# Scores ahead of the turned probabilities, a four-buffer gather and a feed-forward in three bfloat16 parts

## What was changed

Four things change. In `window_attention` TensorE's order within a unit becomes scores, first map (layer 1 only), turns, other maps. In `gather_windows` the orders have four buffers, the three bfloat16 parts are made on ScalarE, VectorE and GpSimd in turn, and matmuls read them where they lie. In `feed_forward` the activations are split in three bfloat16 parts and multiplied with the unscaled bfloat16 weights, three matmuls for one; the scales are applied to the results. The blocks that scaled the weights on GpSimd go, and the scales are loaded and turned in the sorting block.

```diff
@@ window_attention, tensor @@
             def unit(n, slot, half, scores_ahead=True, map_ahead=True):
+                if scores_ahead:
+                    make_scores(slot, (half + 2) * 64, n + 1, n + 3)
+                if map_ahead and MAPS == 4:
+                    make_map(1 - slot, 0, (half + (slot + 1)) * 64, n * MAPS + (MAPS - 1))
                 turn_probs(slot, 0, n * 2 + 1, n * 2 + 1)
                 turn_probs(slot, 1, n * 2 + 2, n * 2 + 2)
-                if map_ahead and MAPS == 4:
-                    make_map(1 - slot, 0, (half + (slot + 1)) * 64, n * MAPS + (MAPS - 1))
-                if scores_ahead:
-                    make_scores(slot, (half + 2) * 64, n + 1, n + 3)
                 if map_ahead:
                     for k in ((1, 2) if MAPS == 4 else (0, 1)):
                         make_map(1 - slot, k, (half + (slot + 1)) * 64, n * MAPS + (MAPS + k - 1))
@@ gather_windows @@
-        by_point = sb("by_point", [P, 4, B, 3, C], BF16)
-        ordered = sb("ordered", [P, 2, METHODS, N], F16)
-        parts = sb("parts", [P, 2, 4, 3, C], BF16)
+        by_point = sb("by_point", [P, 3, 4, B, C], BF16)
+        ordered = sb("ordered", [P, ORDERS, METHODS, N], F16)      # ORDERS = 4
...
+            for b in range(2, B):
+                if b >= ORDERS:
+                    sp.wait_ge(hot_ready, 4 * (b - ORDERS + 1))
+                load_orders(b)
...
+                nc.gpsimd.tensor_tensor(tile_part(2, t), rest[:, t], tile_part(1, t), ALU.subtract).then_inc(split_ready, 1)
...
+            make_hot(0)
+            take_left(0)
+            make_hot(1)
+            for t in range(1, RT):
+                take_left(t)
+            for b in range(2, B):
+                make_hot(b)
...
-                                                   parts[:, half, c, s, :], hot[:, half, c, perm[place], :],
+                                                   by_point[:, s, c, b, :], hot[:, b % 2, c, perm[place], :],
...
+            take_high(0)                      # ScalarE, ahead of its copies
+            for t in range(1, RT):
+                take_high(t)
+                take_middle(t - 1)
+            take_middle(RT - 1)
@@ mix_features and batch_attention, gpsimd @@
-            for c in range(H // P):
-                nc.gpsimd.tensor_tensor(g["gateW"][:, c], g["gateT"][:, c], gate_scale[:], ALU.mult)
...
-                nc.gpsimd.tensor_tensor(g["upW"][:, c], g["upT"][:, c], up_scale[:], ALU.mult)
...
-                nc.gpsimd.tensor_tensor(g["downW"][:, c], g["downT"][:, c], down_scale[:], ALU.mult)
@@ feed_forward @@
-                        ins = nc.tensor.matmul(banks[:, bank, :], w[:, c, f * P:(f + 1) * P], normedT[:, c, :],
-                                               start=(c == 0), stop=(c == HC - 1))
+                        for part in range(3):
+                            ins = nc.tensor.matmul(banks[:, bank, :], w[:, c, f * P:(f + 1) * P], normedT[:, part, c, :],
+                                                   start=(c == 0 and part == 0), stop=(c == HC - 1 and part == 2))
...
+                    for part in range(3):
+                        ins = nc.tensor.matmul(banks[:, t, :], hidden_parts[:, part, f, t * P:(t + 1) * P],
+                                               g["downT"][:, f, :], start=(f == 0 and part == 0),
+                                               stop=(f == FC - 1 and part == 2))
...
+                nc.scalar.activation(hidden_parts[:, 0, f, :], hidden[:, f % 2], ACT.Copy).then_inc(high_ready, 1)
+                act.wait_ge(rest_ready, f + 1)
+                nc.scalar.activation(hidden_parts[:, 1, f, :], hidden_rest[:, f % 2], ACT.Copy).then_inc(middle_ready, 1)
...
+                nc.gpsimd.tensor_tensor(hidden_rest[:, f % 2], hidden[:, f % 2], hidden_parts[:, 0, f, :], ALU.subtract)
...
+                vec.tensor_tensor(hidden_parts[:, 2, f, :], hidden_rest[:, f % 2], hidden_parts[:, 1, f, :],
+                                  ALU.subtract).then_inc(parts_ready, 1)
...
-                vec.tensor_tensor(result[:, t, :], banks[:, t, :], x2[:, t, :], ALU.add).then_inc(result_ready, 1)
+                link(vec.tensor_tensor(result[:, t, :], banks[:, t, :], g["down_scales"][:], ALU.mult))
+                vec.tensor_tensor(result[:, t, :], result[:, t, :], x2[:, t, :], ALU.add).then_inc(result_ready, 1)
```

More of the change, by code:

```diff
@@ L48 @@
 ROWS_TAIL = 16
+ORDERS = 4
 UNIT = STRIPS * POINTS
@@ L216, in _ @@
             sp.dma_start(rows[:], x_in.rearrange("(t q) c n -> (q c) t n", q=BPT)).then_inc(x_loaded, 16)
+            for i, name in enumerate(("gate", "up")):
+                sp.dma_start(scale_rows[:, i, :], g[name + "_scale"].rearrange("(f p) -> f p", p=P))\
+                    .then_inc(scales_in, 16)
+            row = g["down_scale"]
+            sp.dma_start(g["down_scales"][:], bass.AP(row.tensor, row.offset, [[0, P], [1, H]])).then_inc(scales_in, 16)
             gather_keys(sp, 0)
@@ L277, in _ @@
                 ins.then_inc(turned_ready, 1)
+            pe.wait_ge(scales_in, 48)
+            for i in range(2):
+                ins = nc.tensor.transpose(scales_turned[:, i, :], scale_rows[:, i, :],
+                                          g["ident"][0:FF // P, 0:FF // P])
+            ins.then_inc(scales_ready, 1)
         @block.vector
@@ L452, in gather_windows @@
         rows_in = [sem(f"rows_in{t}") for t in range(RT)]
-        turned_ready, step = sem("turned_ready"), sem("split_step")
-        split_ready = sem("split_ready")
-        order_in = [sem("order_in0"), sem("order_in1")]
+        turned_ready, high_ready, left_ready = sem("turned_ready"), sem("high_ready"), sem("left_ready")
+        middle_ready, split_ready = sem("middle_ready"), sem("split_ready")
+        order_in = [sem(f"order_in{i}") for i in range(ORDERS)]
         hot_ready, products_ready, gathered_ready = sem("hot_ready"), sem("products_ready"), sem("gathered_ready")
@@ L459, in gather_windows, with tile_part, turned_tile @@
         block = ctx.enter_context(nc.Block())
+        def tile_part(s, t):
+            return by_point[:, s, :, t * BPT:(t + 1) * BPT, :].rearrange("p c q f -> p c (q f)")
+        def turned_tile(t):
+            return turned[:, t, :].rearrange("p (c f) -> p c f", c=4)
         @block.sync
@@ L466, in load_rows, with load_orders, _ @@
                         .then_inc(rows_in[t], 16)
-            def load_orders(b, parity):
+            def load_orders(b):
                 src = bass.AP(orders.tensor, orders.offset + b * N, [[0, P], [B * N, METHODS], [1, N]])
-                sp.dma_start(ordered[:, parity], src).then_inc(order_in[parity], 16)
-            load_orders(0, 0)
+                sp.dma_start(ordered[:, b % ORDERS], src).then_inc(order_in[b % ORDERS], 16)
+            load_orders(0)
             load_rows(0)
-            load_orders(1, 1)
+            load_orders(1)
             for t in range(1, RT):
                 load_rows(t)
[L477 to L480, removed]
+            for b in range(2, B):
+                if b >= ORDERS:
+                    sp.wait_ge(hot_ready, 4 * (b - ORDERS + 1))
+                load_orders(b)
+        @block.gpsimd
+        def _(pool):
+            for t in range(RT):
+                pool.wait_ge(middle_ready, t + 1)
+                nc.gpsimd.tensor_tensor(tile_part(2, t), rest[:, t], tile_part(1, t), ALU.subtract).then_inc(split_ready, 1)
         @block.vector
@@ L484, in _, with make_hot @@
             vec = nc.vector
[L485 to L493, removed]
+            def make_hot(b):
+                if b >= 2:
+                    dve.wait_ge(products_ready, b - 1)
+                dve.wait_ge(order_in[b % ORDERS], 16 * (b // ORDERS + 1))
                 for c in range(4):
-                    vec.tensor_scalar(hot[:, half, c], ordered[:, half], g["point"][:, c:c + 1], None,
+                    vec.tensor_scalar(hot[:, b % 2, c], ordered[:, b % ORDERS], g["point"][:, c:c + 1], None,
@@ L496, in make_hot @@
                                       ALU.is_equal).then_inc(hot_ready, 1)
[L498 to L542, removed]
+            def take_left(t):
+                dve.wait_ge(high_ready, t + 1)
+                vec.tensor_tensor(rest[:, t], turned_tile(t), tile_part(0, t), ALU.subtract).then_inc(left_ready, 1)
@@ L558, in _, with one_batch @@
                 ins.then_inc(turned_ready, 1)
-            def one_batch(b, half):
-                pe.wait_ge(hot_ready, b * 5 + 5)
+            def one_batch(b):
+                pe.wait_ge(hot_ready, 4 * (b + 1))
+                pe.wait_ge(split_ready, b // BPT + 1)
                 for c in range(4):
@@ L563, in one_batch @@
                         for place in range(METHODS):
-                            ins = nc.tensor.matmul(products[32 * place:32 * place + 32, half, :],
-                                                   parts[:, half, c, s, :], hot[:, half, c, perm[place], :],
```

(78 more changed lines are left out.)

52 lines of the change are left out of this document (26 added, 26 removed).

## The computation

```python
x = x + xattn(ctx_4096, layernorm(x), W_lin1, b_lin1, W_lin2, b_lin2, W_conv1, W_conv2, W_conv3)
x = x + attn(layernorm(x))
x = x + ffn(layernorm(x), gate_wq, gate_scale, up_wq, up_scale, down_wq, down_scale)

def xattn(coords, feats, ...):
    orders = argsort of four space-filling keys of the 512 points of each batch
    windows = ten neighbours of each point in each order
    def layer(f, perm, W_lin, b_lin, W_conv):
        # neighbours by all four orders, mixed by perm, cast to float16
        x16 = [centre, neighbour - centre]          # (16*512, 10, 256), heads of 32
        scores = q q^T / sqrt(32); out = softmax(scores) q
        h = W_conv @ (out @ W_lin.T + b_lin)        # 32 outputs (layer 1), 64 (layer 2)
        return lrelu(instance_norm(h)).max(axis=window)
    feats1 = layer(feats, (2,0,3,1), ...)
    feats2 = layer(feats1, (1,3,0,2), ...)
    return lrelu(instance_norm(W_conv3 @ concat(feats, feats1, feats2)))

def ffn(x, ...):                                     # 512 rows of 512, inner width 1792
    w = wq.astype(float32) * scale[:, None]          # wq: int32 in -128..127
    return (silu(x @ gate.T) * (x @ up.T)) @ down.T
```

## The kernel as it stood

| what | us |
|---|---|
| median of the runs | 1710.01 |
| profiled execution: its time, its span | 1716.35, 1714.6 |
| TensorE busy over the span | 1249.5 (73%) |
| VectorE, ScalarE, GpSimd busy | 1073.2, 664.7, 772.2 |
| layer 0 attention, 400 to 600 us: TensorE, VectorE, GpSimd busy | 183.74, 165.80, 161.66 |
| layer 1 attention, 1100 to 1300 us: TensorE, VectorE, GpSimd busy | 192.77, 125.49, 136.26 |
| gather of layer 0, 200 to 260 us: TensorE, VectorE busy | 45.87, 42.37 |
| from 1550 us on: TensorE busy in the three stretches of 50, 50 and 65 us | 40.10, 50.00, 60.42 |
| feed-forward matmuls: gate, up, down busy | 52.8, 50.3, 48.2 |
| scaling of the weights on GpSimd: gate, up, down | 14.3, 15.0, 18.2 |

### Profiler output for the unedited kernel

How to read it: one execution, slowest core, us unless ns; L and a number is a source line. 1 busy time by engine, 2 the same in 40 slices (tenths; PEclk the granted TensorE clock), 3 DMA queues, 4 the chain that set the end, 5 groups by cost and what they waited for, 6 DMA issues and landing times. The chain is left out here.

```text
span 1714.6 us, 135830 instructions
## 1 busy us (share of the span) xinstructions
PE 1249.5 (73%) x62417; PEld 959.3 (56%) x62417; DVE 1073.2 (63%) x2725; ACT 664.7 (39%) x1244; POOL 772.2 (45%) x608
## 2 busy tenths in 40 slices
PE   3200674798998989927738999999999971036999
PEld 3200222788888888812327888888888860023443
DVE  5996864588887888856555666666666663562110
ACT  5400121455555555502225666666666650001000
POOL 2100002678887888700045666676676723340000
PEclk9655886899999999959969999999999995557999
DMA  6201542566666666534334555555555525311000
GB/s 203 101 25 16 113 97 69 124 163 158 158 162 164 157 163 159 145 84 88 74 92 112 137 129 142 137 131 138 138 132 139 133 63 193 77 25 27 0 0 25
DMA packets 130984, 188.41 MB, mean 110 GB/s; under 512 B 26016, under 2 KB 117760, under 8 KB 130880
## 3 DMA queue, kind: packets, MB, share of 16 engines
q1 hardware_dynamic: 106448, 141.23, 32.4%
q10 hardware_dynamic: 21536, 32.92, 8.8%
q0 software_dynamic: 2896, 13.11, 2.3%
HBM read 49.72 MB, written 7.41 MB: 33 GB/s over the span
## 5 line engine op out<-in xcount | busy, mean ns | idle before, releaser
L785 POOL TENSOR_TENSOR probs<-exps,point_inv 128x480 f32<-128x480 f32 x352 | 367.0, 1061 | 269.4 <-DVE point_inv L1050 265.3
L812 ACT ACTIVATE mapped<-ps_mapped 128x512 f32<-128x512 f32 x528 | 313.0, 594 | 262.6 <-PE ps_mapped L905 261.6
L711 POOL TENSOR_TENSOR vectors<-sorted_rows,centre 128x960 f16<-128x960 f32 x176 | 333.2, 1894 | 23.8 <-DMA centre<-feats_scratch 18.5
L905 PE MATMUL ps_mapped<-w_near,twice 128*30 128x32 f16 (+1 forms) x22528 | 287.0, 190 | 21.6 <-issue 15.5
L905 PEld LDWEIGHTS ps_mapped<-w_near,twice 128*30 128x30 f16 x22528 | 234.4, 94 | 52.5 <-issue 35.6
L819 ACT ACTIVATE probsT<-ps_probsT 128x512 f32<-128x512 f32 x352 | 191.7, 595 | 163.3 <-PE ps_probsT L915 160.4
L938 PE MATMUL outs<-probsT,mapped 128*32 128x30 f32 x16896 | 244.9, 199 | 4.0 <-issue 3.0
L1037 DVE TENSOR_REDUCE row_max<-scores 128x32 f32<-128x320 f32 x176 | 86.4, 491 | 251.3 <-PE scores L892 250.6
L938 PEld LDWEIGHTS outs<-probsT,mapped 128*32 128x32 f32 x16896 | 210.6, 110 | 33.2 <-issue 21.0
L915 PE MATMUL ps_probsT<-ident,probs 128*128 128x128 f32 x1408 | 193.6, 282 | 27.6 <-issue 23.4
L892 PE MATMUL scores<-by_head,apart_points 128*30 128x40 f16 x16896 | 186.5, 186 | 24.2 <-DMA by_head<-vectors 11.2
(11 more groups left out here) (252 smaller groups left out, 1415.1 us busy)
## 6 DMA issues: line engine op xcount, KB each, us to landing
twice<-vectors SPq DMA_DIRECT2D x440, 120.0 KB
by_head<-vectors SPq DMA_DIRECT2D x704, 60.0 KB
twice<-vectors ACTq DMA_DIRECT2D x264, 120.0 KB
ordered<-orders_scratch SPq DMA_DIRECT2D x32, 512.0 KB, 8.4
centre<-feats_scratch SPq DMA_DIRECT2D x128, 64.0 KB
mixed<-feats_scratch SPq DMA_DIRECT2D x4, 1024.0 KB, 11.7
raw<-in_L_ffn_down_wq POOLq DMA_DIRECT2D x4, 896.0 KB, 4.7
raw<-in_L_ffn_gate_wq POOLq DMA_DIRECT2D x4, 768.0 KB, 7.1
```

What stands on the lines that cost most here:

```text
L711: ins = eng.tensor_tensor(vectors[:, n % VSLOTS].rearrange("p (s c j) -> p s c j", s=STRIPS, j=WIN), rows, mids, ALU.subtract)
L785: gp.tensor_tensor(probs[:, n % 2, groups, 0:BLK].rearrange("p b (q j) -> p b q j", q=TRI), exps[:, n % 2, groups].unsqueeze(2).broadcast_ ...
L812: sc.activation(mapped[:, n % 2, k * PER_MAP:(k + 1) * PER_MAP, :], ps_mapped[k % 2][:].rearrange("p (b o) -> p b o", o=O), ACT.Copy).then ...
L905: ins = mm(ps_mapped[k % 2][32 * h:32 * h + BLK, i * O:(i + 1) * O], twice[:, slot, h // 2, points], w_near[:, h, :], start=True, stop=Tru ...
```

## Forecast, written ahead of the run

It took TensorE to bound both attentions and the feed-forward, and loads to bound the gather. From 1710 us, -32 (feed-forward), -8 (blocks before), -40 (gather), -20 (layer 0) and +78 (layer 1) gave 1688 us, between 1650 and 1738 us.

## Measured

Change in run time: +1.7%.

The changed kernel took 1739.99 us (1734.09 to 1742.97, four runs) against 1710.97 us (1707.73 to 1712.45, four runs): a ratio of 1.0168, 95% interval 1.0137 to 1.0199. The forecast was 1688 us.

A forecast was written before the change was run, and what follows sets the result against it.

The forecast's parts named there:

- Layer 1: Attention, layer 1: TensorE stands up to 1.0 us, taken as 0.9 us, in each of 87 units for ScalarE's map copy; +78 us.
- Layer 0: Attention, layer 0: scores no longer stand behind GpSimd's probabilities, and part of TensorE's 8% idle goes; -20 us.
- Gather: Gathers of both layers: shorter load waits, TensorE needing 4.3 us a batch, splits out of VectorE's way; -20 us each, -40 us.
- Feed-forward and the blocks ahead of it: Feed-forward: bfloat16 matmuls take 111 us, net -32 us; two blocks before, without GpSimd's scaling and its loads: -8 us.
- strongest way to a slower time: Whole kernel: layer 1 pays +90 us, layer 0 gives nothing, the gather only half (-20 us); time 1740 us.

## Review

### Why the prediction was wrong

The main cause is the new order of TensorE's work in a unit of the window attention, with the scores moved ahead of the turned probabilities. With the old order put back and everything else as changed the kernel took 1622.14 us, 118 us less than the changed kernel's 1739.99 us and 5.3% under the kernel before. The change holds some 90 us of gains and 118 us of losses, and the losses have two sources.

- Layer 1, forecast +78 us, measured +83.1 us (536.6 to 619.7 us). The mechanism was right. The third of the four maps of a unit needs the PSUM bank that ScalarE empties, and ScalarE copies the first map only behind the two turned banks; the scores used to fill that time. In the trace TensorE waits for that copy 39.7 us in 45 units, 0.88 us each (0.9 us forecast). When ScalarE alone was reordered so that it copies the first map first, the wait fell to 0.1 us, layer 1 to 545.4 us and the kernel to 1658.63 us (one run). The Trainium skill, page "PSUM — Partial Sum Buffer", section "Engine vs sequencer instructions", says that the queues of ScalarE, VectorE and GpSimd are strictly first in, first out; the trace agrees, as the copy that could have gone first stands behind two that could not yet start.
- Layer 0, forecast -20 us, measured +29.8 us (449.3 to 479.1 us). This is the step that failed: "the scores no longer stand behind GpSimd's probabilities, and part of TensorE's 8% idle goes". It failed twice. There was little to win: of 10.3 us of idle time ahead of the turns in 62 units only 1.0 us was a wait for GpSimd's probabilities. The 9.2 us in which TensorE waited for nothing that the profile shows moved to the scores (11.2 us there now), and the idle time as a whole fell by some 7 us over the layer, not 20. And the work moved was taken to be as long in its new place, which the forecast took without a reason. From their start to the start of what follows, the scores of a unit went from 0.97 to 1.47 us, 44 us over 88 units; all else in the unit became 16 us shorter. That is +28 us, against +29.8 measured. With the new order in layer 0 alone the kernel took 1654.75 us, 33 us more than with the old order in both layers, so this loss too is the order's.
- Why the scores became slow is shown in part. The turns, 8 long instructions in 1.07 us, used to run ahead of them, and TensorE's sequencer had passed its last wait 0.54 us before they started. Now the 64 short matmuls of the weighing run ahead, and it passes that wait only 0.06 us before. Four unused long transposes, put ahead of the scores as a pause, brought this lead to 0.39 us and the scores from 1.46 to 1.10 us busy, and the layer grew by 2 to 6 us where the pauses alone are some 50 us. Without a lead the engine goes at the pace of its sequencer, which took 1.33 us for the scores. TensorE by itself took 4.17 us a unit in the old and 4.13 us in the new order, because there its sequencer needed only 0.78 us for them. Beside transfers at 107 GB/s it needed 0.93 us; a busy VectorE, ScalarE or GpSimd made no difference. What slows it from 0.93 to 1.33 us in the kernel stays open: the kernel's transfers are faster (152 GB/s) and issued by two engines that also wait on semaphores, and TensorE's waits there are for values computed in the loop, and none of this was tested by itself.
- Gather, forecast -40 us, measured -17.8 and -25.7 us, -43.5 in all. Right in mechanism and size: VectorE's wait for loaded orders fell from 32.1 to 8.4 us in layer 0, and TensorE became the limit. The split over the layers is uneven, as the second gather gained more than the 20 us forecast and the first less.
- Feed-forward and the blocks ahead of it, forecast -32 and -8 us, measured -46.2 us together. The matmuls are busy for 114.6 us against 151.3 us before (111 forecast), and the longer split leaves TensorE idle for 6.3 us ahead of the first. The blocks ahead gave 11.2 us, a little more than forecast. Most of it is in one place: the four copies on VectorE that stage the queries took 2605 ns each on average beside GpSimd's scaling of the weights and 593 ns without it, 8 us in all. The Trainium skill, page "SBUF — State Buffer", section "SBUF: two separate sides", says that VectorE and GpSimd share a pair of ports as an exclusive lock. It binds a VectorE instruction in a mode that uses both ports, or one with two inputs in SBUF beside a GpSimd instruction that reads SBUF; whoever starts second stands for the whole instruction of the other. The trace agrees in size: two of the copies ran beside multiplications of 3.77 us and took 7.87 us together, two ran beside ones of 1.34 us and took 1.24 us each.
- The prediction also wrote down its strongest way to a slower time, and that sum came to 1740 us, the time that was measured. This is a coincidence: it had a layer 0 that gives nothing and a gather that gives half, while the gather gave all and layer 0 took 30 us. The stated range ended at 1738 us, 2 us short of that sum, since no term allowed layer 0 a loss.

### What to carry to other kernels

Before a piece of work is moved ahead on an engine, ask what it was covering where it stood: here the scores covered a copy on another engine, and when they moved, the copy's order had to move with them (one line on ScalarE was worth 81 us, in one run). An idle gap that closes is not yet a gain: look what released it, and look whether it opens again elsewhere. Price the moved work again in its new place, above all when it is a run of very short instructions that stood behind long ones. And when one change holds several parts, time them apart: three of four were worth 5.3%, and the fourth hid them.

### What the runs showed of the hardware that was not expected

- A run of 96 matmuls of 40 columns, each with its weight load, took 0.76 us from its start to the start of what follows behind long transposes with TensorE alone, and 0.86 us behind other short matmuls; 0.97 us back to back, pauses at the start of the loop included; 0.97 us in the kernel before, behind the transposes, and 1.47 us in the changed kernel, behind short matmuls. The granted clock was 0.98 to 1.00 in all of these, and the single matmul 186 ns in the profile. The busy time of a group of short matmuls holds the gaps between them and is no measure of its work.
- TensorE's sequencer gets ahead of the engine during long instructions and has no lead behind short ones: 0.54 us behind the 8 transposes of the kernel before, 0.39 us behind 4 of them, 0.06 us behind 64 short matmuls. Without a lead the short matmuls come at the sequencer's own pace, 0.78 us for 192 instructions with TensorE alone and 1.33 us in the changed kernel.
- SBUF to SBUF transfers at 107 GB/s slowed TensorE's stream of short matmuls by 8 to 9% (two units took 8.66 us where they took 7.91 us), with no other engine at work. The Trainium skill, page "SBUF — State Buffer", section "SBUF: two separate sides", says that the engines' side and the DMA side cannot contend with each other. This run does not tell where the 8% arise, so it does not contradict the statement about the memory's ports, but a reader should not take from it that transfers cost TensorE nothing.
- A pause can be almost free: 88 times 0.6 us of unused transposes, on an engine that is busy 94% of the time, added 2 to 6 us to the layer.
